# A layer norm shift of one column: two-tensor form or one-scalar form, in a four-stage kernel

**Profile.** One profiled execution on the slowest core, in us unless ns is written; L12 is line 12 of the kernel. 1 busy time (PEld: TensorE's weight loads), 2 busy tenths in 40 slices (PEclk: granted clock), 3 DMA queues, 4 the chain that ended last, 5 costly groups with the idle time before them and its releaser, 6 DMA issues.

```text
span 731.5 us, 12411 instructions
## 1 busy us (share of the span) xinstructions
PE 668.3 (91%) x3939; PEld 386.9 (53%) x3970; DVE 601.9 (82%) x1366; ACT 417.1 (57%) x905; POOL 303.4 (41%) x247
## 2 busy tenths in 40 slices
PE   1788899999999999989999999896999999999996
PEld 0365566666757676844444444453554454544544
DVE  6889899999998895346878875688999998999875
ACT  3746667666767564422222223556877778777744
POOL 2023031323131322310000000058999999999980
PEclk9999999999999999999999999999999999999999
DMA  9971232423240425761333400353577564565621
GB/s 213 255 241 22 80 106 68 109 80 109 66 113 19 126 57 135 269 242 59 115 122 137 142 1 0 58 87 73 93 123 118 117 127 100 112 135 112 116 59 43
DMA packets 138308, 79.74 MB, mean 109 GB/s; under 512 B 115730, under 2 KB 117778, under 8 KB 137236
## 3 DMA queue, kind: packets, MB, share of 16 engines
q1 hardware_dynamic: 135348, 74.03, 40.4%
q0 software_dynamic: 2480, 4.33, 3.3%
q10 hardware_dynamic: 432, 0.79, 0.4%
HBM read 51.20 MB, written 4.19 MB: 76 GB/s over the span
## 4 chain that ended last, share of the span: by engine, by line
PE 50%; DVE 26%; ACT 9%; issue 7%; POOL 5%; DMA 2%; POOLq 0%; SPq 0%; ACTq 0%; DVEq 0%
PE ps L1647 9%; PE ps L1589 8%; PE ps L1604 8%; PE ps L1511 7%; PE ps L1526 5%; PE ps L1442 3%; PE ps L1627 3%; DVE X L969 2%; PE ps L1719 2%; DVE arena L1059 2%; POOL arena L462 2%; ACT arena L736 2%; DVE y_sm L1340 2%; POOL arena L461 2%; PE ps L1687 2%
## 5 line engine op out<-in xcount | busy, mean ns | idle before, releaser
L1511 PE MATMUL ps<-arena 128*128 128x256 f16 x1408 | 159.9, 273 | 10.4 <-DVE arena L1059 6.9
L1511 PEld LDWEIGHTS ps<-arena 128*128 128x128 f16 x1408 | 135.6, 98 | 35.5 <-DVE arena L1059 10.5
L422 POOL TENSOR_TENSOR arena<-arena 128x256 f16<-128x256 f32 x88 | 57.6, 674 | 180.5 <-ACT arena L560 180.1
L1647 PE MATMUL ps<-arena 128*128 128x512 bf16 x486 | 115.4, 380 | 10.5 <-ACT arena L718 7.8
L461 POOL TENSOR_TENSOR arena<-arena 128x1024 f32<-128x1024 f32 x44 | 103.6, 2356 | 43.1 <-DVE arena L1314 39.4
L462 POOL TENSOR_TENSOR arena<-arena 128x1024 f32<-128x1024 f32 x44 | 104.0, 2363 | 0.0
L1647 PEld LDWEIGHTS ps<-arena 128*128 128x128 bf16 x512 | 47.7, 98 | 68.9 <-DVE arena L1306 10.2
L1526 PE MATMUL ps<-arena 128*128 128x512 f16 x352 | 80.3, 385 | 3.6 <-POOL arena L422 3.5
L404 POOL TENSOR_TENSOR rstd_a<-ve_a,mhalf 128x1 f32<-128x1 f32 x32 | 20.5, 640 | 133.1 <-DVE ve_a L859 126.5
L553 ACT ACTIVATE arena<-ps,gs 128x256 f32<-128x256 f32 x88 | 40.6, 465 | 52.6 <-PE ps L1511 52.5
L1719 PE MATMUL ps<-arena 128*128 128x512 bf16 x251 | 59.1, 379 | 2.0 <-ACT arena L780 1.8
(11 more groups left out here) (151 smaller groups left out, 1157.1 us busy)
## 6 DMA issues: line engine op xcount, KB each, us to landing
arena<-in_ctx_t SPq DMA_DIRECT2D x7, 1024.0 KB, 5.5
arena<-in_wg_t SPq DMA_DIRECT2D x16, 256.0 KB, 3.9
arena<-in_wu_t SPq DMA_DIRECT2D x16, 256.0 KB, 4.3
arena<-in_wd_t SPq DMA_DIRECT2D x16, 256.0 KB, 4.8
arena<-in_ctx_n SPq DMA_DIRECT2D x4, 1024.0 KB, 7.6
arena<-in_wg_t SPq DMA_DIRECT2D x4, 1024.0 KB, 4.8
arena<-in_wu_t SPq DMA_DIRECT2D x4, 1024.0 KB, 4.8
arena<-in_wd_t SPq DMA_DIRECT2D x4, 1024.0 KB, 5.3
```

Source lines behind the costliest of these rows:

```text
L422: nc.gpsimd.tensor_tensor(hl[:, c, at:at + 2 * P], b_h[n % 4], hh[:, c, at:at + 2 * P], ALU.subtract).then_inc(b_hl_r, 1)
L1511: last = M(bank(n % 2)[:, 2 * P * i:2 * P * i + 2 * P], W[:, b, c * P:c * P + P], part[:, b, at:at + 2 * P], start=(b == 0 and part is xhT ...
L1647: last = M(bank(2 * (n % 2) + i), d_qT[u][:, b, :], W[:, b, D * n:D * n + D], start=(b == 0), stop=(b == KD - 1))
```

**Starting point.**

| what | value |
|---|---|
| time, median of 3 runs | 733.9 us (733.57 to 734.65) |
| profiled execution: its own time | 733.34 us |
| profiled execution: span | 731.5 us |
| TensorE busy | 668.3 us, 91% |
| VectorE busy | 601.9 us, 82% |
| ScalarE busy | 417.1 us, 57% |
| GpSimd busy | 303.4 us, 41% |
| 64 to 290 us (stages a and b): TensorE / VectorE / ScalarE / GpSimd busy of 226 us | 212.0 / 205.2 / 147.1 / 61.0 us |
| 495 to 670 us (stage d): the same, of 175 us | 164.1 / 159.9 / 136.7 / 161.7 us |
| shift in stage b, 14 times: mean | 224 ns |
| shift in stage d, 12 times: mean | 337 ns |

**Reference program.**

```python
def _layernorm(x, axis=-1, eps=1e-05):
    m = jnp.mean(x, axis=axis, keepdims=True)
    v = jnp.var(x, axis=axis, keepdims=True)
    return (x - m) / jnp.sqrt(v + eps)
...
    x = x + _L0_xattn_ref(_layernorm(x, axis=-1), ctx_2048)                          # stage a
    x = x + _L0_ffn_ref(_layernorm(x, axis=-1), L0_ffn_gate_w, ...)                  # stage b
    x = x + _L1_xattn_ref(_layernorm(x, axis=-1), ctx_2048, mask_BxS2_bk0)           # stage c
    x = x + _L1_ffn_ref(_layernorm(x, axis=-1), L1_ffn_w_gate, L1_ffn_w_up, L1_ffn_w_down)  # stage d
...
def _L0_ffn_ref(...):
    g = jnp.einsum('th,ih->ti', xf, gate_w) * gate_s
    u = jnp.einsum('th,ih->ti', xf, up_w) * up_s
    out = jnp.einsum('ti,hi->th', silu(g) * u, down_w) * down_s
...
def h_bitlinear(x, w):
    return jnp.einsum('bsh,oh->bso', act_quant(fwht(x)), weight_quant(w))
def _L1_ffn_ref(hidden_states, w_gate, w_up, w_down):
    gate = h_bitlinear(hidden_states, w_gate)
    up = h_bitlinear(hidden_states, w_up)
    return h_bitlinear(silu(gate) * up, w_down)
```

**Patch.** The column `shift` is computed in stages b and d by `tensor_scalar`, whose tensor input is the mean (one column), and which multiplies it first by the constant -1.0 and then by the scalar in memory `rstd` (one for each partition). Before, it was `scalar_tensor_tensor`, with the mean as the first tensor, the constant -1.0 as the scalar and `rstd` as the second tensor. The operands, the result, the place in the program, the wait ahead and the semaphore behind are the same.

```diff
@@ def b_center(j)
                 u = j % 2
                 dve.wait_ge(st_rstd["b"], j + 1)
-                V.scalar_tensor_tensor(shift[:, u, :], mv["b"][:, u, 0:1], -1.0, rstd["b"][:, u, :],
-                                       ALU.mult, ALU.mult).then_inc(b_shift, 1)
+                V.tensor_scalar(shift[:, u, :], mv["b"][:, u, 0:1], -1.0, rstd["b"][:, u, :], ALU.mult, ALU.mult).then_inc(b_shift, 1)
@@ def d_center(j, u)
                 dve.wait_ge(st_rstd["d"], j + 1)
-                V.scalar_tensor_tensor(shift[:, u, :], mv["b"][:, u, 0:1], -1.0, rstd["b"][:, u, :],
-                                       ALU.mult, ALU.mult).then_inc(d_shift, 1)
+                V.tensor_scalar(shift[:, u, :], mv["b"][:, u, 0:1], -1.0, rstd["b"][:, u, :], ALU.mult, ALU.mult).then_inc(d_shift, 1)
```

**Outcome.** Change in run time: -0.24%.

| | before | after |
|---|---|---|
| time, median of 10 runs each | 734.34 us (733.57 to 735.38) | 732.39 us (731.66 to 733.16) |
| profiled execution: its own time / span | 733.34 / 731.5 us | 732.43 / 730.6 us |
| busy, TensorE / VectorE / ScalarE / GpSimd | 668.3 / 601.9 / 417.1 / 303.4 us | 669.7 / 599.9 / 416.9 / 303.4 us |

The ratio after to before is 0.9976 (95% interval 0.9967 to 0.9984): 1.95 us faster between the medians, 1.2 to 2.4 us by the interval.

A forecast was written before the change was run, and what follows sets the result against it. Second stage bounded by TensorE and VectorE together, last by TensorE, VectorE and GpSimd almost alike. Gain 2.1 + 0.5 - 0.6 = 2.0 us, about 0.3 lost to next waits: 733.9 - 1.7 = 732.2 us, range 730.9 to 734.2 us.

The forecast's parts named there:

- the new form isn't held: At shifts beside GpSimd operations: two-tensor form is held until GpSimd ends, new form not; a similar instruction ran in 0.20 us.
- up to 2.1 us from TensorE's wait: Last stage: removing the long shift takes away up to 2.1 us of TensorE waiting.
- about 0.3 us to be lost to the waits that end next: Of the 2.0 us sum, about 0.3 us is lost to the next waits.
- The rival of 735.1 us: GpSimd sets the pace, TensorE's 2.14 us are given back, 1.2 us added; slower by over 0.2% had chance 0.08.
- at least 0.5 us for the longest shift of stage b: Second stage: at least 0.5 us removed, as the longest shift took 674 ns instead of 151.
- The added 0.05 us: All 26 shifts: some 0.045 us more each, 1.2 us on VectorE at most, about half reaching the end.

**Why the prediction was right in its outcome, and where its terms were off.**

**The cause.** The old form reads two tensors from the core's memory. Where such a shift began on VectorE behind one of GpSimd's operations, it stood until that operation had ended. In the kernel before that happened once where it mattered: the shift of tile 4 in stage d began 0.07 us after a GpSimd operation of 2.34 us and took 2.29 us in place of 0.16. ScalarE's normalisation waited 3.23 us for it, TensorE's transposes 2.14 us. With the new form the shift takes 0.21 us at the same place, TensorE's wait is gone, and the step from tile 4 to tile 5 takes 14.89 us in place of 16.84. That is 1.95 us, as is the difference of the medians (734.34 and 732.39 us); that they agree to the hundredth is chance, as the interval of the latter is 1.2 to 2.4 us. Three runs settle it. With the new form in this one shift of the 26 the kernel took 732.38 us against 734.11; with the old form back in it alone, 734.59 us; and with all 26 in the old form, but GpSimd's operation begun after the shift, 732.37 us.

**The hold is in the form.** The prediction expected that the new form isn't held, from an instruction of that form that ran 0.20 us in the middle of a GpSimd operation. That step was right. Sixteen added instructions on columns unrelated to GpSimd took 24.5 us in the old form and 3.3 us in the new, and the kernels 754.05 and 734.05 us. The Trainium skill, SBUF — State Buffer, section "Who interferes with whom", states that a VectorE instruction with two inputs from that memory contends with a GpSimd instruction that reads it; the trace agrees: an added instruction in the old form, begun 0.46 us into a GpSimd operation of 2.35 us, took 1.91 us and ended with it. GpSimd's operations here both read and write that memory, so no run shows which of the two matters. The same section of the Trainium skill also states that a VectorE instruction with at most one such input, outside the 2-port modes, doesn't contend; the trace agrees with that too, at 0.20 us for the new form. A `scalar_tensor_tensor` with one tensor in the accumulator memory wasn't held either: 745 to 761 ns in all 60 of the changed kernel.

**The share that reaches the end.** The prediction took up to 2.1 us from TensorE's wait and expected about 0.3 us to be lost to the waits that end next. The step gave 1.95 us, so only about 0.15 us was lost. TensorE had stood idle, and VectorE was released 2.1 us earlier. The rival of 735.1 us had it that GpSimd sets the pace behind, so that TensorE's time is given back. But GpSimd was itself waiting for VectorE: it stood 2.29 us before its next butterfly step with the old form, 0.34 us with the new. This is where the rival failed.

**Stage b: a term that didn't come.** The prediction credited at least 0.5 us for the longest shift of stage b, 674 ns. That shift did become 0.21 us, but it belongs to the last tile of the stage; the distance from its 1/sqrt to tile 4's in stage d is 210.65 us before and after, so it gave nothing. With the 14 shifts of stage b changed alone the kernel took 734.35 us against 734.11, a ratio of 1.0001 (0.9992 to 1.0009). From tile 2 to tile 15 of stage b three kernels with the old form there took 218.83, 219.21 and 219.23 us, and five with the new form 218.98 to 219.06 us: neither a gain nor a loss is seen.

**The added 0.05 us: a term that was too large.** The new form takes about 0.05 us longer on VectorE (204 ns for 151, and 214 ns for 159), and the prediction let 0.6 us of that, over 26 shifts, reach the end. The traces show none of it in stage b, as said above, and in stage d about 0.05 us at most over the ten tile steps behind tile 5 (156.17 us with the new form there, 156.11 to 156.14 us with the old, in executions without a dip of the clock). In stage d VectorE waited for GpSimd's 1/sqrt ahead of all 12 shifts, and ScalarE waited for only one of them. In stage b ScalarE did wait for 13 of the 14, so why nothing of it reaches the end there isn't shown; ScalarE was busy for 147.1 of 226 us in that stretch, TensorE for 212.0.

The predicted gain was 2.1 + 0.5 - 0.6 - 0.3 = 1.7 us. It was near the measured 1.95 us because the first term, the wait of TensorE, was right, and by luck in the rest: the 0.5 us that didn't come and the 0.6 us that were hardly there cancel.

**What to carry to other kernels.**

Where VectorE and GpSimd run side by side, look at the longest execution of each small VectorE line, not the mean: a one-column instruction that reads two tensors from the core's memory can cost nearly a whole GpSimd operation (2.29 of 2.34 us here), and the form with one tensor and a scalar in memory, 0.05 us longer, wasn't held. Credit only the collision whose end the bottleneck engine waited for (2.14 us at one tile here); the four others, shifts of stage b that took 0.28 to 0.67 us, gave nothing that can be seen. If the form can't change, an order in which GpSimd's next operation starts behind the small one does as well (732.37 us).

**What was unexpected of the hardware.**

- The hold depends on a race of under 0.2 us. In stage d the first shift began 0.07 us after GpSimd's next long operation and took 2.29 us; the other eleven began 0.10 to 0.26 us ahead of it and took 0.16.
- Sixteen instructions on one column, one a tile of stage d, added on VectorE beside GpSimd's operations, made the kernel 20.0 us slower in the two-tensor form than in the one-scalar form, though an unheld one takes 0.2 us or less in either.
- The granted clock averaged 0.61 over 3.5 us in the profile of the changed kernel, with TensorE busy for 0.63 of the 2.5 us before, and the ten tile steps that contain the stretch took 156.66 us against 156.12. In the kernel before TensorE was nearly as idle there (0.46 of 2.0 us) and the clock stayed at 1.00. With the old form everywhere and GpSimd's later start the same thing appeared (0.50 for 3 us, 156.70 us), and with the one costly shift alone in the new form it didn't (156.11 us), so it isn't tied to the form of the shift. What decides it stays open.
